# Border pixels on partitions at equal distances, convolution groups in pairs, and the FFN's limit on every second f16 element

### What does this kernel compute?

```python
V = _conv1x1(x, Wv, bv)
QK = _conv1x1(x, Wqk, bqk)
...                                   # windows, softmax(q k + bias + mask) v -> out
Vp = jnp.pad(V, ((0, 0), (0, 0), (2, 2), (2, 2)), mode='reflect')
conv = lax.conv_general_dilated(Vp, Wdw, (1, 1), 'VALID', feature_group_count=C, ...)
return _conv1x1(conv + out, Wp, bp)   # added to x

h = jax.nn.relu(_qlinear(x, W1, b1))  # 96 -> 384; inputs of each product rounded to fp8e5, sums to f16
y = _qlinear(h, W2, b2)               # 384 -> 96
```

### What does the change do?

The pixels of a block get a new order over the partitions: runs of four pixels lie at equal distances (`PLACES`: first partition, distance), so that the border copies read and write partitions at such distances. Their number stays 7 per side and chunk (10 in the last band). The convolution's groups go two own, two halo, with six instead of five open. VectorE's limit on the inner values goes over the even f16 elements first and the odd ones then. The table's copies in the setup become 16 instead of 6, and GpSimd's wrapping copies 8 instead of 2 per band (8 instead of 3 for the second kind, last band only).

```diff
+PLACES = ((2, 12), (10, 12), (1, 12), (5, 12), (49, 4), (9, 12), (3, 12), (6, 12),
+          (0, 12), (4, 12), (8, 12), (48, 4), (50, 4), (7, 12), (11, 12), (51, 4))
+def place(p):
+    first, every = PLACES[p // 4]
+    return first + every * (p % 4)
+def halo_copies(w):
+    own, other, side = 64 * w, 64 * (1 - w), 1 if w else -1
+    for k, (of, down, step) in enumerate(((LAST_ROWS, -1, side), (OUTER, 1, side),
+                                          (LAST_ROWS + 12, -1, 0), (FIRST_ROWS + 8, 1, 0))):
+        yield own + 3 + 16 * k, other + place(of), PLACES[of // 4][1], 4, down, step
+    yield own, own, 4, 16, -1, 0
+    yield own + 1, own + 1, 4, 16, 1, 0
+    yield own + 2, other, 3, 16, 0, side
...
-        OPEN = 5
+        OPEN = 6
...
-            yield own, own + LAST_ROWS, 16, -1, 0
-            yield own + 16, own + FIRST_ROWS, 16, 1, 0
-            yield own + 32, other + OUTER, 16, 0, side
-            yield own + 48, other + LAST_ROWS, 4, -1, side
-            yield own + 52, other + OUTER, 4, 1, side
-            yield own + 56, other + LAST_ROWS + 12, 4, -1, 0
-            yield own + 60, other + FIRST_ROWS + 8, 4, 1, 0
...
-                    eng.dma_start(view(area, REGION * chunk + PART * row, parts, (1, n), at=to),
-                                  view(v_own, v_at(chunk, source) + side, parts, (1, n), at=of)
+                    eng.dma_start(view(area, REGION * chunk + PART * row, parts, (1, n), at=to, every=4),
+                                  view(v_own, v_at(chunk, source) + side, parts, (1, n), at=of, every=of_every)
...
-                for g in range(GROUPS + OPEN):
-                    if g < GROUPS:
-                        from_own(g)
-                    if g >= OPEN:
-                        from_halo(g - OPEN)
+                for g in range(OPEN):
+                    from_own(g)
+                for g in range(0, GROUPS, 2):
+                    for k in (g, g + 1):
+                        from_halo(k)
+                    for k in (g + OPEN, g + OPEN + 1):
+                        if k < GROUPS:
+                            from_own(k)
...
-                            last = v.tensor_scalar(y[:, j, :], y[:, j, :], cols[:, 9 + j:10 + j], 0.0, ALU.add, ALU.max)
+                            half = y[:, j, :].rearrange("p (n b) -> p b n", b=2)
+                            last = v.tensor_scalar(half, half, cols[:, 9 + j:10 + j], 0.0, ALU.add, ALU.max)
...
-                for a, b in ((0, 12), (20, 40)):
-                    last = gp.tensor_copy(blocks[:, :, NB - 1, 64 + a:64 + b], blocks[:, :, 0, 64 + a:64 + b])
+                for k in (0, 1, 2, 5, 6, 7, 8, 9):
+                    first, every = PLACES[k]
+                    run = slice(64 + first, 64 + first + 3 * every + 1, every)
+                    last = gp.tensor_copy(blocks[:, :, NB - 1, run], blocks[:, :, 0, run])
```

More of the change, by code:

```diff
@@ L87, in build, with view @@
         power, eps = sb("power", [128, 12]), sb("eps", [128, 12])
-        def view(t, offset, parts, *dims, at=0):
+        def view(t, offset, parts, *dims, at=0, every=1):
             whole = t[:]
             step = whole.ap[0][0]
-            return bass.AP(whole.tensor, whole.offset + at * step + offset, [[step, parts]] + [list(d) for d in dims])
+            return bass.AP(whole.tensor, whole.offset + at * step + offset, [[every * step, parts]] + [list(d) for d in dims])
         def cutter(t, size):
@@ L316, in v_at @@
             return PAD + PLANE * chunk + PART * row + NB * c + b
-        def halo_copies(w):
-            own, other, side = 64 * w, 64 * (1 - w), 1 if w else -1
-            yield own, own + LAST_ROWS, 16, -1, 0
-            yield own + 16, own + FIRST_ROWS, 16, 1, 0
-            yield own + 32, other + OUTER, 16, 0, side
-            yield own + 48, other + LAST_ROWS, 4, -1, side
-            yield own + 52, other + OUTER, 4, 1, side
-            yield own + 56, other + LAST_ROWS + 12, 4, -1, 0
-            yield own + 60, other + FIRST_ROWS + 8, 4, 1, 0
         def border_copies(wrap):
@@ L338, in copy_borders @@
                 eng.wait_ge(s_st[stored % STORES], 16 * UN // STORES)
-            for to, of, parts, down, side in halo_copies(w):
+            for to, of, of_every, parts, down, side in halo_copies(w):
                 def copy(row, source, rows):
                     n = PART * rows
-                    eng.dma_start(view(area, REGION * chunk + PART * row, parts, (1, n), at=to),
-                                  view(v_own, v_at(chunk, source) + side, parts, (1, n), at=of)
+                    eng.dma_start(view(area, REGION * chunk + PART * row, parts, (1, n), at=to, every=4),
+                                  view(v_own, v_at(chunk, source) + side, parts, (1, n), at=of, every=of_every)
                                   ).then_inc(s_halo[chunk], 16)
@@ L938, in constants @@
                 near_keys = ps[:, 3, 0:192].rearrange("p (c r h) -> p h r c", c=WS, h=HEADS)
-                at_key = 0
+                spots = iter(PLACES)
                 for row_first, r0, r1, c0, c1 in KEY_RUNS:
[L941 to L948, removed]
+                    many = 4 // (c1 - c0 if row_first else r1 - r0)
+                    for k in range(r0 if row_first else c0, r1 if row_first else c1, many):
+                        first, every = next(spots)
+                        keys = table[:, 0, :, first:first + 3 * every + 1:every]
+                        if row_first:
+                            last = v.tensor_copy(keys.rearrange("p h (r c) -> p h r c", r=many), near_keys[:, :, k:k + many, c0:c1])
+                        else:
+                            last = v.tensor_copy(keys.rearrange("p h (c r) -> p h c r", c=many),
+                                                 near_keys[:, :, r0:r1, k:k + many].rearrange("p h r c -> p h c r"))
                 link(last)
@@ L1092, in body @@
                     windows = blocks[:, :, 1:NB, :].rearrange("p r b (w k) -> p r (b w) k", w=2)
-                    for a, b in ((4, 8), (28, 48), (56, 64)):
-                        gp.tensor_copy(windows[:, WROWS - 1, :, a:b], windows[:, WROWS, :, a:b])
+                    for k in (1, 7, 8, 9, 10, 11, 14, 15):
+                        first, every = PLACES[k]
+                        run = slice(first, first + 3 * every + 1, every)
+                        gp.tensor_copy(windows[:, WROWS - 1, :, run], windows[:, WROWS, :, run])
                 meet(pool, "pool")
@@ L1136, in _, with _runs @@
             over_bands(pool, body)
-def _pixels(np):
+def _runs():
     order = []
@@ L1144, in _pixels @@
         order += run if row_first else sorted(run, key=lambda a: (a[1], a[0]))
+    return order
+def _pixels(np):
+    order = [a for _, a in sorted((place(p), a) for p, a in enumerate(_runs()))]
     row, col = np.array(order * 2).reshape(2, 64, 2).transpose(2, 0, 1)
@@ L1192, in _conv_index @@
     own = tap(row.reshape(-1), wide, row.reshape(-1), wide)
[L1193 to L1199, removed]
+    halves = []
+    for w in range(2):
+        rows, columns = np.zeros(64, int), np.zeros(64, int)
+        for to, of, every, parts, down, side in halo_copies(w):
+            into, at = to - 64 * w + 4 * np.arange(parts), of + every * np.arange(parts)
+            rows[into] = row[at // 64, at % 64] + WS * down
+            columns[into] = wide[at] + BK * side
+        halves.append(tap(rows, columns - WS * w, row[w], col[w]))
     return own, np.concatenate(halves)
```

### What does the profiler show before the change?

One profiled execution on the slowest core, in us unless ns is written; L12 is line 12 of the kernel. 1 busy time (PEld: TensorE's weight loads), 2 busy tenths in 40 slices (PEclk: granted clock), 3 DMA queues, 4 the chain that ended last, 5 costly groups with the idle time before them and its releaser, 6 DMA issues. The chain is left out here.

```text
span 932.2 us, 34606 instructions; the slowest of 8 cores (924.4 to 932.2 us)
## 1 busy us (share of the span) xinstructions
PE 786.1 (84%) x13931; PEld 612.9 (66%) x13931; DVE 669.4 (72%) x2420; ACT 610.6 (66%) x1265; POOL 568.3 (61%) x506
## 2 busy tenths in 40 slices
PE   6778898999877978999977978999977787899984
PEld 4556766777656856677755856677755675577762
DVE  4571567999971557999992366999988163578886
ACT  3563177999774068899865057899868106689874
POOL 3230147898882046899884035898987003589997
PEclk9868989999988989999998989999999998889996
DMA  6784411122214421122213521122222530001111
GB/s 166 218 264 93 97 54 53 53 62 70 62 43 99 85 78 52 54 70 62 70 53 73 110 79 53 45 62 70 62 78 69 117 67 27 20 28 53 53 53 51
DMA packets 42847, 70.57 MB, mean 76 GB/s; under 512 B 7360, under 2 KB 38472, under 8 KB 42688
## 3 DMA queue, kind: packets, MB, share of 16 engines
q1 hardware_dynamic: 40449, 61.26, 23.2%
q10 hardware_dynamic: 2240, 7.11, 3.6%
HBM read 41.55 MB, written 12.58 MB: 58 GB/s over the span
## 5 line engine op out<-in xcount | busy, mean ns | idle before, releaser
L713 ACT ACTIVATE kept<-ps 64x256 f32<-64x256 f32 (+3 forms) x384 | 188.2, 490 | 170.8 <-PE ps L668 122.3
L713 ACT ACTIVATE area<-ps 128x384 f32<-128x384 f32 (+4 forms) x450 | 221.6, 552 | 101.3 <-PE ps L703 41.9
L1073 POOL TENSOR_TENSOR small<-small,power 128x4 f32<-128x4 f32 (+4 forms) x98 | 135.4, 1382 | 80.7 <-DVE small L883 78.5
L1105 POOL TENSOR_TENSOR area<-area 128x768 f32<-128x768 f32 x64 | 94.1, 1470 | 85.8 <-DVE area L1010 85.5
L1058 DVE TENSOR_SCALAR area<-area,cols 128x512 f16<-128x512 f16 x192 | 129.0, 722 | 2.8 <-ACT area L713 2.4
L1003 DVE TENSOR_TENSOR area<-ps,table 128x384 f32<-128x384 f32 x144 | 66.4, 507 | 62.7 <-PE ps L532 59.4
L447 PE MATMUL ps<-wv_s,win 97*64 97x96 f32 x1428 | 89.4, 277 | 22.6 <-ACT win L713 19.9
L1130 POOL CAST area<-area 128x1536 fp8e5<-128x1536 f16 x64 | 96.7, 1510 | 18.9 <-DVE area L1058 18.9
L970 DVE COPY v_own<-ps 128x408 f32<-128x408 f32 (+1 forms) x64 | 38.2, 608 | 89.5 <-PE ps L568 88.9
L447 PEld LDWEIGHTS ps<-wv_s,win 97*64 97x64 f32 x1428 | 74.5, 156 | 38.9 <-issue 28.0
L624 PEld LDWEIGHTS ps<-kept,area 128*64 128x64 f32 x1536 | 69.5, 145 | 43.2 <-issue 39.4
(11 more groups left out here) (84 smaller groups left out, 1589.5 us busy)
## 6 DMA issues: line engine op xcount, KB each, us to landing
kept<-in_xr SPq DMA_DIRECT2D x93, 192.0 KB, 2.5
area<-in_xw SPq DMA_DIRECT2D x64, 192.0 KB, 2.5
out<-area SPq DMA_DIRECT2D x64, 192.0 KB, 1.9
conv_own<-in_own SPq DMA_DIRECT2D x16, 384.0 KB, 6.7
area<-v_own ACTq DMA_DIRECT2D x40, 102.0 KB
area<-v_own SPq DMA_DIRECT2D x40, 102.0 KB
conv_halo<-in_halo SPq DMA_DIRECT2D x16, 192.0 KB, 7.0
area<-v_own ACTq DMA_DIRECT2D x60, 25.5 KB
```

Of the source, the lines that this page charges most:

```text
L713: return nc.scalar.activation(o, i, ACT.Copy, scale=scale)
L1073: gp.tensor_tensor(small[:, k, 2, lo:hi], small[:, k, 1, lo:hi], power[:, lo:hi], ALU.pow).then_inc(s_rl, 1)
L1105: gp.tensor_tensor(pp, pp, rowmax.unsqueeze(2).broadcast_to([128, 12, 64]), ALU.subtract).then_inc(s_sub, 1)
```

### What were the times without the change?

| | |
|---|---|
| median of 3 runs | 937.56 us (936.46 to 940.55) |
| the profiled execution, its time | 934.03 us |
| its span, slowest core | 932.2 us (cores 924.4 to 932.2) |
| PE busy | 786.1 us (84%) |
| DVE busy | 669.4 us (72%) |
| ACT busy | 610.6 us (66%) |
| POOL busy | 568.3 us (61%) |
| L1058, 192 instructions, busy | 129.0 us, 722 ns each |
| PE waiting for `area<-v_own` before L568 | 12.0 us in 5 waits |

### Faster or slower?

Run time stayed within half a per cent, up by 0.48%.

| | before | after |
|---|---|---|
| median, 20 runs each | 935.81 us | 940.40 us |
| ratio after to before | | 1.0048, 95% interval 1.0030 to 1.0065 |
| span of the profiled execution, slowest core | 932.2 us | 936.3 us |
| the FFN's limit, 192 instructions | 129.0 us, 722 ns each | 164.2 us, 924 ns each |
| DVE busy | 669.4 us | 697.3 us |

The change makes the kernel about half a per cent slower. The forecast was 919 us, 2% faster. Two large effects nearly cancel: the steps lose and the passages between bands gain.

The account below looks back on a forecast made before the run. The prediction took VectorE to set the pace in the first three bands' steps, GpSimd to lead in the last, and TensorE to be on the convolution's path. Gains of 14 + 5 - 1 = 18 us gave 919 us, range 908 to 931.

Parts of the forecast that it names:

- the strided limit: FFN inner values in the steps: every second f16 element, three in 1.8 us, 0.45 less; 14 us gained together.
- the border parts: Border convolution over four bands: paired groups and strided partitions for the border copies, 5 us gained for both.
- the setup: Setup of the kernel: the ten added table copies cost at most 1 us.
- that plain rate: VectorE: a 768-element reduction needs 0.95 us, or 0.87 to the next start; scaled to 512 elements about 0.6.
- a short operation mostly waited: FFN's limit, 722 ns on average: a short operation that mostly waits, thought to be for GpSimd.
- The pace of a step: Attention and FFN steps, first three bands: VectorE sets the pace, busy 113.9 of 120 us; 15 us, about 3 taken back.
- the last band, which the prediction gave to GpSimd: Last band's steps: GpSimd leads, busy 121.1 of 152 us; gain 2 us, its conversion waiting 0.2 us less a step.
- the pairing: Convolution on TensorE: about 11 of 22 switches per band removed at 0.11 us, 1.2 us a band, 5 over four.
- the strided partitions may shorten this slightly: TensorE's waits for border copies, about 12 us in all, slightly shorter, though faster groups ask for the copies sooner.

### Why was the prediction wrong?

The forecast was 919 us: 14 us gained by the strided limit, 5 by the border parts, 1 lost in the setup. The kernel went from 935.81 to 940.40 us, a ratio of 1.0048 (1.0030 to 1.0065).

**The main cause is the strided limit, with the wrong sign.** The step that failed was: "I expect every second f16 element to go at that plain rate without the wait: 1.8 us for three, 0.45 less." The strided form still waits for GpSimd, and holds it up for longer. The kernel before with this edit alone took 956.16 us beside 934.95, 21 us slower (ratio 1.0227, 1.0198 to 1.0257). Three limits take 2.81 us from start to next start in place of 2.25, in which the median of one rose from 914 to 1066 ns.

The prediction was right that a short operation mostly waited: with three of GpSimd's operations cut to a quarter, the contiguous limit's median fell from 914 to 346 ns. It was wrong that striding would end this. In the same setting the strided limit had 508 ns, not the 0.6 us that a 768-element reduction scaled to 512 suggested. Nothing in the profile before showed a strided f16 operation, so that the price and the freedom from waiting were both assumed. The two ran as they had, in turns; the distance from GpSimd's last end to the limit's end only grew from 150 to 316 ns. By the traces, the loss is 20 us as a mean of eight cores, of which 9.4 lie in the attention steps, 7.5 in the FFN steps that end the first three bands, and 1.9 in those that end the last.

The Trainium skill, VectorE: DVE Perf Modes, section "What auto-detection actually checks", says that f16 at step 1 from SBUF to SBUF runs in the mode that uses both read ports and packs pairs; a step other than 1 rules out the packing but not the two ports, if the outermost dimension is even, as the 2 halves are here. By that rule and the page's table of modes (section "Side-by-side: where the cycles go for N=2048 bf16") the strided limit makes 2 elements a cycle instead of 4, an estimated 133 ns longer for 512 elements at the page's 0.96 GHz; the trace has 162 (346 to 508). SBUF — State Buffer, section "SBUF: two separate sides", says that an operation in a two-port mode and one of GpSimd exclude each other for a whole instruction; the traces agree, with limits that end mostly 150 ns (contiguous) or 316 ns (strided) after GpSimd's operation, and whose median falls from 914 to 346 and from 1066 to 508 ns when GpSimd has less to do.

**The pace of a step.** The prediction took VectorE, busy for 113.9 of 120 us, as what sets the pace in the first three bands, so that a limit shorter by 0.45 us would shorten 33 steps by about as much. That step failed as well, whatever form the limit has. Five late steps of the second band took 46.0 us before. With GpSimd's three operations on a quarter and the contiguous limit down to 346 ns they took 46.0 us again, though VectorE was busy for 43.2 us in place of 44.8 and GpSimd for 34.6 in place of 41.6; with the strided limit in the same setting (VectorE 40.1 us) also 46.0. In the last band, which the prediction gave to GpSimd, five late steps took 41.2 us in all three. So a shorter wait would have gained nothing in these steps; only the first six or so of a band got shorter with less work on GpSimd (the second to sixth from 8.1 to 9.3 us down to 7.3 to 8.7). TensorE (43.7 of 46.0 us) and ScalarE (41.5) kept their load; what holds these steps at 9.20 us stays open.

With GpSimd's full work the strided limit lengthened a late step from 9.20 to 9.47 us, with VectorE busy for 46.7 of 47.4 us in five. This fits a cycle of VectorE and GpSimd that had been just short enough for 9.20 us and no longer was. In one such step GpSimd's subtraction grew from 0.88 to 1.03 us, its multiplication from 0.83 to 0.89 and its wait before the conversion from 0.21 to 0.38. How much of the longer step is VectorE's own longer work and how much GpSimd's longer waits was not separated by a run. With GpSimd's operations on a quarter the strided limit cost only 5 to 7 us in all (one run of each form), and nothing in the late steps.

**The border parts: right sign, mis-sized.** The prediction said 5 us for the pairing of the groups and the copies together, nearly all from the pairing. Measured together with the contiguous limit: 921.71 us beside 934.95, 13 us faster (ratio 0.9859, 0.9816 to 0.9902). The shares were the other way round. The pairing alone gave nothing, 937.11 us and a ratio of 1.0021 (0.9988 to 1.0053), as TensorE's waits for border copies went from 11.9 to 16.2 us (means of eight cores). The new partitions and copies alone gave 9 us, 928.56 beside 937.24 (ratio 0.9887, 0.9827 to 0.9947). The term "the strided partitions may shorten this slightly" was the one too small: the packets of ScalarE's queue went from 240 to 160 ns, and a band's copies from 27.2 to 21.4 us. TensorE's waits for copies fell from 11.9 to 6.5 us with the new partitions alone (means of eight cores). They were no bound for the gain: ScalarE's issue of seven copies stood ahead of its last FFN copy, for which TensorE waits too, and that issue fell from 6.65 to 4.38 us. The pairing's own saving is in the trace (1.72 to 1.57 us a pair). Over the convolutions of three bands it took nothing off alone (105.9 us with and without), and 4 us once the copies were faster (95.6 to 91.6 us), means of eight cores. In the whole kernel's time this is not clear of the noise, since 0.9887 and 0.9859 lie within each other's intervals.

The Trainium skill, SBUF — State Buffer, section "Door 1: The DMA port swizzle", says that bits 4 to 2 and bit 6 of a partition's number choose its DMA port, so that 16 partitions in a row reach 4 ports, and 16 at a distance of 4 reach 8. The trace agrees in direction: a third less time a packet, not half.

**The setup.** A loss of 1 us for the ten added table copies is too small to show: up to the first product of the convolution pass 77.8 us before, 78.3 with the partitions alone and 76.7 in the changed kernel, means of eight cores that differ by several us among themselves.

### What carries over to other kernels?

A fast VectorE operation whose length varies with no idle time before it may be waiting for GpSimd; before giving it a slower form to free it, check that the form really stops the waiting, with one small run. If it doesn't, it may hold the other engine up for longer, and both pay. An engine that is busy for 97% of a step need not set its pace: take work off it in a run, even at the price of a wrong result, and see whether the step gets shorter. Where an engine issues DMAs ahead of an operation that others wait for, the length of the issue can be on the critical path, and it is worth trying another layout of partitions in the copies: here it made the issue a third shorter.

### What did the runs show of the hardware that was not expected?

- A limit of 128x512 f16 in place took 346 ns contiguous and 508 ns as two halves of every second element (medians, with three of GpSimd's operations cut to a quarter). Both forms took turns with GpSimd's operations at full work, with medians of 914 and 1066 ns.
- Seven border copies of the same bytes were issued in 6.65 us with partitions in a row and in 4.38 us with partitions at equal distances; the mean packet of that queue went from 240 to 160 ns.
- The same 96 elements on GpSimd had a median of 350 ns and a longest of 1.01 us in one kernel, and 412 ns and 1.42 us in another in which only VectorE's access pattern was different.
- Five late steps took 46.0 us with VectorE busy for 44.8, 43.2 or 40.1 us of them and GpSimd for 41.6, 34.6 or 34.0.
